# Smaller token tiles, 32-row picks, placed job order and a mask after the exponential in a four-block attention kernel

## What was changed

- Norms, transposes, feed-forward blocks, output projections and everything behind the last round work on tiles of 128 tokens with jobs of their own, where they worked on 256.
- In `ST` the masking matmuls are gone; a job `cut` on VectorE takes the minimum of the exponentials of a diagonal tile and `kept` (0 or 3.0e38). The masking matmuls of the first scores stay.
- Picks contract 32 rows in place of 128. Their matrices are built on VectorE; they were built on ScalarE. A fifth operand (q of the cross attention, second half) is picked, so that it no longer passes through DRAM.
- The order of job groups gets 181 offsets (`AHEAD`), and the planner's costs are changed.
- Fillers are put where the planner sees TensorE idle for over 0.8 us, into the job's own bank.
- Two activation tables of the last part are loaded after other jobs; some casts move from VectorE to ScalarE; the store is split in two.

```diff
-PICKED = (("q", 0, 0), ("k", 0, 0), ("kc", 0), ("k", 1, 1))
+PICKED = (("q", 0, 0), ("k", 0, 0), ("kc", 0), ("k", 1, 1), ("q", 2, 1))
+
+CAST_BY_ACT = (("q", 0, 0), ("k", 0, 0), ("kc", 0))
...
+AHEAD = {
+    ("PV", 0, 1): -3, ("PV", 1, 0): -1, ("S", 0, 0): 23, ("S", 1, 0): -6, ("S", 1, 1): -3, ("S", 2, 0): 2,
+    ("ST", 0, 1): -1, ("ST", 1, 1): 4, ("ST", 2, 1): 61, ("Sd", "c", 0): 10, ("Sd", "c", 1): 43, ("Sd", "d", 0): 10,
...
+def group_of(job):
     what = job[0]
-    if what in ("acc", "out"):
-        return round_of(job[1])[1] == 0
-    if what in ("mid", "stk"):
...
-    rank = {(j, i): r + FIRST_HALF_AHEAD * first_half_chain(j) for (j, i), r in rank.items()}
+    rank = {(j, i): r + AHEAD.get(group_of(j), 0.0) for (j, i), r in rank.items()}
...
+        if e == "PE" and unit:
+
+            gap = start - max(clock[e], free[unit])
+            if gap > 0.8:
+                fillers[j] = int(FILLED_SHARE * (gap - 0.2) / FILLER)
...
-            add(("ST", c, kt), "AB", [mm(n + P * diagonal(c, kt), 1 if kt == "B" else 4, False), act(columns)], [("nm", c), before,
+            add(("ST", c, kt), "AB", [mm(n, 1 if kt == "B" else 4, False), act(columns)], [("nm", c), before,
                 ("PV", *steps[steps.index((c, kt)) - SLOTS]) if steps.index((c, kt)) >= SLOTS else None])
             before = ("ST", c, kt)
+            if diagonal(c, kt):
+                add(("cut", c, kt), None, [dve_sb(4 * P)], [before, ("kept",)])
...
             await_taken(pe, ("ST", c, kt))
+            if diagonal(c, kt):
+                pe.wait_ge(cut_done, nth[("DVE", ("cut", c, kt))])
...
-                mm = pe.matmul(ps[:, j * HT:j * HT + HT - q0], k, q, start=True, stop=not masked)
-                if masked:
-                    mm = pe.matmul(ps[:, j * HT:j * HT + P], maskb[:, :], identb[:, :], start=False, stop=True)
+                mm = pe.matmul(ps[:, j * HT:j * HT + HT - q0], k, q, start=True, stop=True)
...
+            elif what == "kept":
+
+                ps = await_bank(dve, job)
+                dve.tensor_scalar(kept[:, :], ps[:, 0:P], 0.0, 3.0e38, ALU.is_equal, ALU.mult).then_inc(frees(job), 1)
+            elif what == "cut":
+                _, c, kt = job
+                await_taken(dve, ("kept",))
+                await_taken(dve, ("ST", c, kt))
+                e = slot(c, kt)[:, :, 0:P]
+                dve.tensor_tensor(e, e, kept[:, :].unsqueeze(1).to_broadcast([P, 4, P]), ALU.min).then_inc(cut_done, 1)
...
-            src = xo if k in (8, 9, 10) else half(x if k == 7 else tm, hf)
+                await_taken(pe, ("ffn", 1, t))
+            src = xo if k in (8, 9, 10) else x if k == 7 else tm
             ps = claim(pe, job)
-            for t in range(TPH):
-                mm = pe.transpose(ps[:, t * P:(t + 1) * P], src[:, t, :], ident[:, :])
-            mm.then_inc(fills(job), 1)
+            pe.transpose(ps[:, 0:P], src[:, t, :], ident[:, :]).then_inc(fills(job), 1)
...
-                mm = pe.matmul(ps[:, m * HT:(m + 1) * HT], w[:, (first + m) * P:(first + m + 1) * P],
-                               fm[:, cols(hf)], start=True, stop=True)
-                if m == FC // 2 - 1:
-
-                    mm.then_inc({"hid": hid_half, "gate": gate_half, "lin": lin_half}[what], 1)
+                mm = pe.matmul(gate_cols(ps, m) if what == "gate" else ps[:, m * P:(m + 1) * P],
+                               w[:, (first + m) * P:(first + m + 1) * P], fm[:, tile_cols(t)], start=True, stop=True)
+                if what == "gate" and m == FC // 2 - 1:
+
+                    mm.then_inc(gate_half, 1)
...
-                    mm = pe.matmul(ps[:, i * n:(i + 1) * n], picks[0 if key[0] == "q" else 1][:, term, 2 * g + i, :],
-                                   parts[:, o, term, 0:n], start=(term == 0), stop=(term == 2))
+                    mm = pe.matmul(ps[:, i * n:(i + 1) * n], picks[r, 0 if key[0] == "q" else 1, term, i, :],
+                                   parts[r, o, term, 0:n], start=(term == 0), stop=(term == 2),
+                                   tile_position=(KB * g, 0))
...
-        KEPT_BUSY = {("turn", 8, 0): 11, ("turn", 9, 0): 11, ("turn", 10, 0): 8, ("pv", "m"): 1, ("pt", "c"): 2,
-                     ("pv", "c"): 1, ("Sd", "c"): 1, ("pt", "d"): 2, ("pv", "d"): 1, ("Sd", "d"): 1, ("qd", "c"): 1,
-                     ("qd", "d"): 1, ("h1",): 1, ("h2",): 1}
-
-        BUSY_BETWEEN_LAYERS = {("turn", 2, 1): 22, ("ffn", 0, 1): 3}
-
...
-            pe.wait_ge(freed["ACC"], rounds)
-            for _ in range(n):
-                pe.matmul(bank("ACC").rearrange("p (a t) -> p a t", t=P), identb[:, :],
-                          identb[:, :].unsqueeze(1).to_broadcast([P, 4, P]), start=True, stop=True)
+        def pe_keep_busy(pe, job):
+
+            ps = claim(pe, job)[:, 0:4 * P].rearrange("p (a t) -> p a t", t=P)
+            for _ in range(FILLERS[job]):
+                pe.matmul(ps, identb[:, :], identb[:, :].unsqueeze(1).to_broadcast([P, 4, P]), start=True, stop=True)
 
         def pe_job(pe, job):
             what = job[0]
-            if job in KEPT_BUSY:
-                pe_keep_busy(pe, KEPT_BUSY[job], ROUNDS)
-            if job in BUSY_BETWEEN_LAYERS:
-                pe_keep_busy(pe, BUSY_BETWEEN_LAYERS[job], rounds_summed_before(job))
...
-        TABLE_AFTER = {2: ACT.Gelu, 9: ACT.Gelu, 10: ACT.Exp}
+        TABLE_AFTER = {("pt", "c"): ACT.Gelu, ("h2",): ACT.Exp}
 
         free_columns = iter(range(6))
+
+        def act_fetch_for_next(act, job):
+
+            if job[0:-1] in TABLE_AFTER and all(ORDER["ACT"].index(job) >= ORDER["ACT"].index((*job[0:-1], t))
+                                                for t in range(OT)):
+                act_fetch(act, TABLE_AFTER[job[0:-1]])
 
...
-        picks_f = [b[:, 0:3 * PAIRS * P // 2] for b in (hid0.rearrange("p f m t -> p (f m t)"),
-                                                       late.rearrange("p a t -> p (a t)"))]
-        picks = [b.bitcast(BF16).rearrange("p (k pr m) -> p k pr m", k=3, pr=PAIRS) for b in picks_f]
-        lin_s = probs_t.rearrange("p t k n -> p (t k n)").rearrange("p (m t) -> p m t", m=FC)
+
+
+        picks = late[:, 0, 0:2 * 3 * 2 * P // 2].bitcast(BF16).rearrange("p (s k i m) -> p s k i m", s=2, k=3, i=2)
+        ident32 = sb("ident32", [P, KB], BF16)
+        lin_s = late[:, 1].rearrange("p (n m t) -> p n m t", n=2, m=FC)
...
+            elif what == "sels":
+                dve.memset(picks[:], 0.0).then_inc(picks_begun, 1)
+                dve.wait_ge(consts, 5)
+                with nc.allow_low_precision("one of the four terms is 1, the others are 0"):
+                    dve.tensor_reduce(ident32[:, :], identb.rearrange("p (b m) -> p m b", m=KB), AX.X, ALU.max)\
+                       .then_inc(picks_begun, 1)
+                dve.wait_ge(picks_begun, 2)
+                src = ident32.rearrange("p (i par r) -> p i par r", i=2, r=DH)
+                for side, slots in enumerate((Q_SLOTS, K_SLOTS)):
+                    rows_of = picks[:, side].rearrange("p k i (par m) -> p k i par m", par=2)
+                    for term in range(3):
+                        for k in slots[term]:
+                            i = dve.tensor_copy(rows_of[:, term, :, :, NEG + k:NEG + k + KR - TERMS + 1:TERMS], src)
+                i.then_inc(picks_set, 1)
...
+            elif what == "mid":
+                o = op_no[job[1:]]
+                m = S if job[1] == "kc" else HT
+                await_taken(act, job[1:])
+                act.copy(parts[:, o, 1, 0:m], raw[:, o, 0:m]).then_inc(mid_ready[o], 1)
...
+            dve.bn_stats(st[:, t, :], src).then_inc(stats_done, 1)
...
-                await_taken(sp, ("pv", "d"))
-                sp.dma_start(out.rearrange("(t p) d -> p t d", p=P), to[:, :, :]).then_inc(stored, 16)
+                t = job[1]
+                await_taken(sp, ("pv", "d", t))
+                sp.dma_start(out[t * P:(t + 1) * P, :], to[:, t, :]).then_inc(stored, 16)
...
-            elif what == "sels":
-                act.wait_ge(consts, 5)
-                act.wait_ge(picks_cleared, 2)
-                src = identb.rearrange("p (h r) -> p h r", r=DH)
-                for side, slots in enumerate((Q_SLOTS, K_SLOTS)):
-                    rows_of = picks[side].rearrange("p k pr (par m) -> p k (pr par) m", par=2)
-                    for term in range(3):
-                        for k in slots[term]:
-                            i = act.copy(rows_of[:, term, :, NEG + k:NEG + k + KR - TERMS + 1:TERMS], src)
-                i.then_inc(picks_set, 1)
...
```

More of the change, by code:

```diff
@@ L221, in split @@
         return ("stk", *key)
-    for name, there in (("rows", 2.5), ("x0", 2.2), ("x1", 3.1), ("w0", 4.0), ("ctx", 4.8), ("w1", 5.2), ("mask", 5.5),
-                        ("bc0", 6.0)):
+    for name, there in (("rows", 3.0), ("x0", 3.1), ("x1", 5.8), ("w0", 6.0), ("ctx", 7.0), ("w1", 7.5), ("mask", 8.0),
+                        ("bc0", 8.5)):
```

(106 more changed lines are left out.)

603 lines of the change are left out of this document (288 added, 315 removed), and 12 rows, old and new, of the table AHEAD.

## What the kernel has to compute

```python
# block 1 (causal over tokens, plus 154 context keys), 16 heads of 8
qkv = (_ln(x, g1, be1) @ w_qkv + b_qkv).reshape(b, t, 3, h, dh)
k = jnp.concatenate([k_self, k_ctx], axis=1); v = jnp.concatenate([v_self, v_ctx], axis=1)
scores = jnp.einsum('bthd,bshd->bhts', q, k) * scale
scores = jnp.where((j >= t) | (j <= i), scores, -jnp.inf)
x = x + jnp.einsum('bhts,bshd->bthd', jax.nn.softmax(scores, axis=-1), v).reshape(b, t, d)
x = x + (jax.nn.gelu(_ln(_ln(x, g2, be2), gf, bf) @ w1 + b1) @ w2 + b2)
# block 2: x += attention over x (16 heads, 512 keys); x += attention over context (154 keys);
#          x += (lin * g * sigmoid(1.702 g)) @ Wff2, (lin, g) = ln(x) @ Wff1
# block 3: one head of 128: attention over x with norm and skip, then over the context
#          (norm, norm), then gelu(x @ f0) @ f1, gelu, skip, norm
# block 4: out = x + softmax(q k^T / sqrt(128)) v over the context, one head
```

## The kernel as it stood

| what | value |
|---|---|
| three runs | 304.89, 305.85, 325.55 us, median 305.85 |
| profiled execution | 302.48 us, span of the page 300.6 us |
| TensorE matmul / VectorE / ScalarE / GpSimd busy | 248.6 / 173.9 / 168.7 / 52.2 us |
| granted TensorE clock, mean of a core | 0.947 to 0.953 |
| chain of work that ended last | PE 59%, DVE 14%, ACT 13%, issue 9% |

### One profiled run, no edit

One profiled execution on the slowest core, in us unless ns is written; L12 is line 12 of the kernel. 1 busy time (PEld: TensorE's weight loads), 2 busy tenths in 40 slices (PEclk: granted clock), 3 DMA queues, 4 the chain that ended last, 5 costly groups with the idle time before them and its releaser, 6 DMA issues.

```text
span 300.6 us, 6193 instructions; the slowest of 8 cores (298.6 to 300.6 us)
## 1 busy us (share of the span) xinstructions
PE 248.6 (83%) x2203; PEld 139.7 (46%) x2203; DVE 173.9 (58%) x492; ACT 168.7 (56%) x289; POOL 52.2 (17%) x123
## 2 busy tenths in 40 slices
PE   0788999999967987697999999987788876859575
PEld 0456675455444534463444444443243565625133
DVE  5578676979922463868688773275362455352431
ACT  5643766566788616034777778868458543403222
POOL 8304233301110111101011020023021200020100
PEclk9999999999999997867999999999979999986879
DMA  6930052110000060012000001201200000000000
GB/s 150 319 120 2 28 152 43 26 34 2 3 0 2 21 181 11 0 52 55 0 3 2 0 2 30 77 2 53 55 0 2 1 2 0 0 0 2 0 0 17
DMA packets 14242, 10.91 MB, mean 36 GB/s; under 512 B 2381, under 2 KB 13831, under 8 KB 14087
## 3 DMA queue, kind: packets, MB, share of 16 engines
q1 hardware_dynamic: 13591, 9.99, 11.9%
q10 hardware_dynamic: 624, 0.54, 0.7%
HBM read 7.41 MB, written 3.12 MB: 35 GB/s over the span
## 4 chain that ended last, share of the span: by engine, by line
PE 59%; DVE 14%; ACT 13%; issue 9%; POOL 2%; ACTq 1%; POOLq 0%; DVEq 0%
PE psum L865 10%; PE psum L835 9%; PE psum L797 6%; DVE mx L1372 5%; PE psum L765 3%; PE psum L877 3%; ACT E L1185 2%; PE psum L895 2%; PE psum L1020 2%; PE psum L733 2%; ACT q_stack L1173 2%; PE psum L861 2%; PE psum L814 2%; PE psum L718 2%; DVE st L1319 2%
## 5 line engine op out<-in xcount | busy, mean ns | idle before, releaser
L1372 DVE TENSOR_REDUCE mx<-psum 128x2 f32<-128x308 f32 (+5 forms) x176 | 94.1, 583 | 24.8 <-PE psum L793 10.0
L1185 ACT ACTIVATE E<-psum 128x1024 f32<-128x1024 f32 (+1 forms) x72 | 70.3, 977 | 32.4 <-PE psum L835 21.0
L1173 ACT COPY q_stack<-psum 2x512 bf16<-2x512 bf16 x48 | 27.5, 572 | 17.7 <-PE psum L814 16.9
L835 PE MATMUL psum<-q_stack,k_stack 114*128 114x256 bf16 (+1 forms) x224 | 35.7, 270 | 0.7 <-ACT hid L1203 0.7
L865 PE MATMUL psum<-E,v_self 128*9 128x256 f32 (+1 forms) x448 | 33.1, 366 | 0.9 <-ACT acc_s L1193 0.6
L797 PE MATMUL psum<-k_stack,q_stack 114*128 114x512 bf16 (+3 forms) x96 | 28.2, 328 | 1.6 <-ACT q_stack L1163 0.3
L1623 POOL TENSOR_SCALAR nm<-mx 128x8 bf16<-128x8 f32 x24 | 5.8, 243 | 128.1 <-DVE mx L1372 78.0
L835 PEld LDWEIGHTS psum<-q_stack,k_stack 114*128 114x128 bf16 x224 | 20.9, 99 | 9.0 <-issue 3.7
L1484 DVE RECIPROCAL rden<-psum 128x8 f32<-128x8 f32 x24 | 4.9, 205 | 27.2 <-PE psum L1020 27.1
L977 PE MATMUL psum<-identb 128*128 128x512 bf16 x68 | 20.3, 427 | 0.0
L1611 POOL TENSOR_TENSOR rs<-ve,nhalf 128x2 f32<-128x2 f32 x17 | 12.1, 712 | 45.3 <-DVE ve L1326 45.3
(11 more groups left out here) (183 smaller groups left out, 428.1 us busy)
## 6 DMA issues: line engine op xcount, KB each, us to landing
q_stack<-q_scratch SPq DMA_DIRECT2D x10, 192.0 KB, 3.3
wset<-in_weights SPq DMA_DIRECT2D x1, 1664.0 KB, 15.1
bc<-in_bc SPq DMA_DIRECT2D x1, 960.0 KB, 11.3
q_scratch<-parts SPq DMA_DIRECT2D x5, 192.0 KB, 2.1
wset<-in_weights SPq DMA_DIRECT2D x1, 832.0 KB, 9.1
k_stack<-k_scratch SPq DMA_DIRECT2D x4, 192.0 KB, 4.1
q_scratch<-parts SPq DMA_DIRECT2D x5, 128.0 KB, 1.9
k_scratch<-parts SPq DMA_DIRECT2D x2, 192.0 KB, 3.0
```

The costliest lines, as they stand in the source:

```text
L835: mm = pe.matmul(ps[:, j * HT:j * HT + HT - q0], k, q, start=True, stop=not masked)
L1173: i = act.copy(q_stack[r:r + NEG, HALVES * a + hf, 4 * g + r // TILE_ROWS:4 * g + 4:2, :], ps.bitcast(BF16)[r:r + NEG, 0:2 * HT].rearrange ...
L1185: r = act.activation(e[:, :, 0:m], ps.rearrange("p (j t) -> p j t", j=4)[:, :, 0:m], ACT.Exp)
L1372: dve.tensor_reduce(o, src, AX.X, ALU.max).then_inc(frees(job), 1)
```

## Expected

It took TensorE to bound the rounds and one serial chain the part behind the last; 7 + 8 + 2.5 + 2 + 2 - 5 = 16.5 us took 305.9 to about 289 us, range 278 to 300.

## Measured

Change in run time: -3.4%.

The changed kernel takes 295.35 us (median of 4 runs, 294.26 to 295.56) beside 305.52 us before: ratio 0.966, 95% interval 0.960 to 0.972, so 10.2 us less. The profiled execution took 295.56 us, its slowest core 293.8 us.

A forecast was written before the change was run, and what follows sets the result against it.

The forecast's parts named there:

- The order, priced at 2 us: Whole kernel: reordering the jobs by offsets, not priceable by rows, counted as 2 us of gain.
- The other parts, priced at 14.5 us net: All forecast terms but the reordering: gains of 7, 8, 2.5 and 2 us, less 5 us of added cost.
- The mask: Transposed scores: 10.4 us of mask matmuls leave TensorE, 16 minima go to VectorE, which has room; 7 us of gain.
- The way to the other side that the prediction named: Rounds: minima queue behind maxima on VectorE, small jobs fill gaps, eating the tail's gain; 312 us; slower given 0.07.
- 8 us for tiles: Behind the last round: with tiles apart, a tile's chain has one instruction per norm step, not two; 8 us gain.
- 2.5 us for table loads: Before the last query projection and the hidden layer: table loads move out of the chain; 2.5 us of gain.
- The start, 2 us: Kernel start: smaller picks built on VectorE, and a pick replacing a trip through DRAM, give about 2 us.
- The charge, 5 us for smaller pieces: Feed-forward matmuls with halved columns: 4 us more TensorE, plus more small evictions on ScalarE and VectorE; 5 us charged.

## Review

### Why the prediction was right, and where its sum was wrong

It said that the kernel gets faster, to 289 us with a range of 278 to 300. Measured were 295.35 us, so the direction and the range held, but its sum of 16.5 us was 10.2 us, and most of its terms were missized, so that the cause it gave is not the one that was found. That the time still fell into the range is luck in good part: the term that it could not price made up for those that it priced too high.

**The order, priced at 2 us, is the main cause.** With the 181 offsets replaced by the old rule and all the rest of the change kept, the kernel took 305.3 us, 1.0003 times the time before (0.998 to 1.003). So in this kernel the offsets decide over 10.5 us, the whole gain. About 8 us of them belong to the jobs of the rounds and ahead of them: with the other 68 offsets taken out the kernel took 297.6 us, and the last round ended where it does with all of them. The planner's own sum said 13.6 us for the offsets. The failed step is the sentence that the reordering can't be priced by rows; 2 us were put down without any ground. What the runs show of the way it works: under the old rule TensorE waits 1.1 us for minima and 1.3 us for maxima from 40 to 107 us, and with the offsets for neither; and eight later rounds take 35.3 us under the old rule and 32.2 with the offsets, both at full clock. Whether offsets alone would have sped up the kernel before was not tried: they name jobs that it doesn't have.

**The other parts, priced at 14.5 us net, bring nothing under the old order.** The change adds 21.4 us to VectorE (173.9 to 195.3 us), 10.9 of them minima; from 60 to 100 us that engine went from 24.8 to 33.3 us of 40.

- *The mask, "7 us of gain".* Its premise was that the masking matmuls are 10.4 us of TensorE. They last 219 ns each, but the next matmul starts 58 ns after one of them begins, and together they hold TensorE up for 4.5 us. The minima last 685 ns each and the next instruction starts some 600 ns after, so they hold VectorE for about 9.6 us. Put alone into the kernel before, with the order planned anew by the old rule, the exchange gave a ratio of 0.998 (0.994 to 1.002), so nothing that can be told from zero; TensorE there waited 1.2 us for minima from 40 to 107 us. With the masking matmuls put back into the changed kernel it took about 3.2 us more by the ratios, whose intervals overlap; of that about 1.5 us lie in the rounds that hold the mask, on all eight cores, and most of the rest came in later rounds, where the clock of five cores fell. The way to the other side that the prediction named, minima that queue on a fuller VectorE, is seen in these waits, but it is a small part; the gain was small to begin with.
- *The tail, 8 us for tiles and 2.5 us for table loads.* Behind the last round the cores need 60.3 us in place of 65.9, so 5.6 us. The mechanism holds: a norm step takes 0.36 us in place of 0.62 for a pair, one instruction for each tile, and the loads moved behind other jobs. On core 0 the way from the first maximum of the first one-head attention to that of the second fell from 14.5 to 12.2 us and on to the third from 21.9 to 19.1, but the stretch from the last round to the first of them only from 22.9 to 22.2 and the last one grew from 6.5 to 7.5. Part was given back to a run of 21 fillers, planned for a fast TensorE, that lasted 6.4 us as the clock fell beneath it and held two transposes for 0.8 us after their data were there. With the old order only 2.0 of the 5.6 us are seen. How much is due to tiles and how much to table loads was not measured apart.
- *The start, 2 us.* The first round ends 7.9 us later. Much of that is work done ahead, as the eighth ends 2.7 us earlier. The start wasn't tested by itself for the place where the picks are built.
- *The charge, 5 us for smaller pieces.* Of it 4 us were for TensorE, reckoned from 466 ns for 256 columns and 278 ns for 128. These durations overlap too: the 48 matmuls of 256 columns took 12.6 us in all and the 96 of 128 columns 12.9, so 0.3 us more. The price is paid elsewhere: VectorE runs 51 more instructions beside the 16 minima, and the reciprocal root on GpSimd takes 579 ns for one tile where it took 712 ns for two, 19.6 us in place of 12.1 in all. The Trainium skill says in "VectorE: DVE Perf Modes", in the section on the TRN2 errata, that operations that read SBUF pay a fixed extra latency per instruction. The trace agrees that much of an instruction's time is fixed: adding 128 columns to the tokens takes VectorE 290 ns and adding 256 takes 426.

**What the low clock did.** The mean granted clock fell from about 0.95 to 0.91. At the start that costs little: with the early picks back at 128 rows the clock of the slowest core from 16 to 50 us rose from 0.75 to 0.95, and the kernel took 295.3 us, no less than without that. That run's first maximum started 1.1 us later, behind copies that build its matrices, and its first round ended 0.2 us later, so about 1 us may be hidden there. Later it costs more. From the eighth to the ninth round the cores of the changed kernel take 42.0 to 45.6 us at 0.80 to 0.74; the one core of the variants that kept 1.00 took 38.5 us. In the tail cores at 0.99 need 57.0 us and the changed kernel's, at 0.93 to 0.86, 58.6 to 61.9 us. By these cores, the full clock in both stretches would make a core of the changed kernel 5 to 11 us faster, as an estimate; the sum lacks 6 us. But the kernel before also ran at a lowered clock in these stretches, and what the change alone lost to the clock was not measured. The fillers as a whole earn 5.4 us (300.45 us without any of them), the 20 at the start nothing (295.14 us without them). What makes the rounds end 4.6 us later under the old order than in the kernel before stays open.

### What to carry to other kernels

Where a planner fixes one order for all engines, a change of the order is a term of its own, and may be the largest: run the changed work under the old rule before crediting the work. Price a matmul by the distance to the start of the next one and not by its duration: here 219 ns stood for 58 ns, and what looked like 10.4 us of matmuls against 10.9 us of minima was 4.5 against about 9.6. Place fillers by what they last at the low clock, or a run meant to bridge a gap becomes the chain.

### What the runs showed of the hardware

- Matmuls overlap in the profile. A masking matmul of 128 columns lasts 219 ns and the next one starts 58 ns after it begins. In the kernel before, 64 of them have durations that cover 10.4 us and hold TensorE up for 4.5 us.
- The recorded clock can read 1.00 while TensorE is slow. With no fillers at the start the record is 1.00 from 20 to 26 us, but matmuls of 128 columns last 312 ns, as they do where the record says 0.50 (1.2 GHz), and not the 219 ns of the full clock (2.4 GHz). The Trainium skill warns in "TensorE: Matmul & The Clock Gate", under its caveats on HAM traces, that these events have been seen to be unreliable; here the durations decide, and they agree with it.
- The height of a matmul seems to matter for the clock. In the changed kernel the clock of the slowest core had fallen to 0.50 at 16.3 us, and 24 picks of 32 rows that ran from 16.5 to 20.3 us without a gap did not bring it back: it stayed at 0.50 up to 26 us. With the same picks over 128 rows it was at 1.00 from 16 to 24 us on the slowest core, and over 20 to 36 us matmuls of 128 columns took 220 to 273 ns on the other cores, against 292 to 313 ns. The Trainium skill says in "TensorE: Matmul & The Clock Gate", in its part on the clock gate, that the clock follows how busy TensorE has been. Busy time alone doesn't tell these two apart in the right direction: from 16 to 24 us TensorE was busy 6.2 us of 8 at the low clock and 5.2 us at the full one. But the work ahead of the picks differed too (TensorE was busy 2.6 us from 12 to 16 us in the changed kernel and 4.0 us in the other), so one run does not settle it.
- What the clock is worth depends on what else is full. A stretch of 34 us at 0.95 in place of 0.75 left the end of the first round at 48.7 against 48.5 us, as VectorE was busy 29.4 of those 34 us. From the eighth round to the ninth the same work took 38.5 us at 1.00, 42.0 to 42.5 at 0.80 and 45.6 at 0.74.
